# Five-tile score rows in two equal products, a 64-row remainder stacked to 128 partitions, and shifted first slots

**Trace summary.** One profiled execution on the slowest core, in us unless ns is written; L12 is line 12 of the kernel. 1 busy time (PEld: TensorE's weight loads), 2 busy tenths in 40 slices (PEclk: granted clock), 3 DMA queues, 4 the chain that ended last, 5 costly groups with the idle time before them and its releaser, 6 DMA issues.

```text
span 722.0 us, 14347 instructions
## 1 busy us (share of the span) xinstructions
PE 669.3 (93%) x4838; PEld 580.7 (80%) x4838; DVE 498.6 (69%) x918; ACT 409.0 (57%) x847; POOL 344.2 (48%) x334
## 2 busy tenths in 40 slices
PE   3979998699999998899959999999999999998998
PEld 3658887488999987678848889988898899887887
DVE  3485773499788872458766878878888878836563
ACT  5335554465666623425567777777777777721440
POOL 5246644334344340338855365748475665634210
PEclk9788999999999999999979999999999999999999
DMA  4006000691000000000000000000000000310001
GB/s 163 1 20 275 2 3 2 201 224 58 0 0 0 0 2 0 1 0 1 1 0 1 16 16 31 15 15 15 15 15 15 29 7 22 123 40 1 1 7 52
DMA packets 9674, 25.08 MB, mean 35 GB/s; under 512 B 3424, under 2 KB 7136, under 8 KB 8928
## 3 DMA queue, kind: packets, MB, share of 16 engines
q1 hardware_dynamic: 9632, 24.51, 10.8%
HBM read 23.40 MB, written 1.11 MB: 34 GB/s over the span
## 4 chain that ended last, share of the span: by engine, by line
PE 81%; DVE 9%; ACT 4%; issue 3%; POOL 1%; DMA 1%; SPq 0%; DVEq 0%; ACTq 0%; POOLq 0%
PE PS L153 11%; PE PS L154 10%; PE PS L155 10%; PE PS L863 9%; PE PS L850 6%; PE PS L845 6%; PE PS L846 5%; PE PS L876 5%; PE PS L874 5%; PE PS L597 2%; PE PS L304 2%; PE PS L771 2%; PE PS L849 1%; PE PS L209 1%; PE PS L317 1%
## 5 line engine op out<-in xcount | busy, mean ns | idle before, releaser
L888 DVE TENSOR_TENSOR PTL<-PS,PTH 128x512 fp32r<-128x512 f32 x192 | 100.3, 551 | 24.1 <-ACT PTH L883 24.0
L933 DVE TENSOR_REDUCE RT<-PS 128x1 f32<-128x1024 f32 (+7 forms) x128 | 96.5, 754 | 21.6 <-PE PS L850 19.5
L927 ACT ACTIVATE P<-PS,RT 128x1024 f32<-128x1024 f32 (+7 forms) x128 | 95.5, 751 | 18.4 <-DVE RT L933 17.5
L883 ACT CAST PTH<-PS 128x512 fp32r<-128x512 f32 x192 | 83.9, 484 | 32.8 <-PE PS L863 32.7
L845 PE MATMUL PS<-KH,QH 128*128 128x512 f32 x192 | 73.3, 382 | 7.0 <-DVE KL L1560 6.0
L863 PE MATMUL PS<-IDF,P 128*128 128x128 f32 x576 | 76.7, 273 | 0.1
L850 PE MATMUL PS<-KH,QL 128*128 128x512 f32 x192 | 72.4, 377 | 0.0
L863 PEld LDWEIGHTS PS<-IDF,P 128*128 128x128 f32 x576 | 65.7, 140 | 5.2 <-ACT P L927 0.4
L846 PE MATMUL PS<-KL,QH 128*128 128x512 f32 x192 | 67.3, 350 | 0.0
L874 PE MATMUL PS<-PTH,KVHL 128*128 128x512 f32 x192 | 66.4, 350 | 0.9 <-DVE QT L946 0.5
L570 DVE SCALAR_TENSOR_TENSOR X<-PS,CMB,X 128x256 f32<-128x256 f32 x160 | 65.4, 476 | 0.0
(11 more groups left out here) (269 smaller groups left out, 1845.9 us busy)
## 6 DMA issues: line engine op xcount, KB each, us to landing
RLB<-sums SPq DMA_DIRECT2D x16, 256.0 KB, 3.3
WO<-in_wo SPq DMA_DIRECT2D x1, 3072.0 KB, 29.3
UP<-in_up SPq DMA_DIRECT2D x1, 2560.0 KB, 9.7
DOWN<-in_down SPq DMA_DIRECT2D x1, 2560.0 KB, 15.4
WQN<-in_wqn SPq DMA_DIRECT2D x1, 1536.0 KB, 6.4
WV<-in_wv SPq DMA_DIRECT2D x1, 1536.0 KB, 13.9
GU<-in_gu SPq DMA_DIRECT2D x1, 1536.0 KB, 7.4
X<-in_x SPq DMA_DIRECT2D x2, 512.0 KB, 4.0
```

Of the source, the lines that this page charges most:

```text
L888: nc.vector.tensor_tensor(PTL[:, n % 4, cols], pt_bank(n), f(PTH[:, n % 4, cols]), ALU.subtract)\
L927: nc.scalar.activation(p_rows(tt)[:, 0:(tt + 1) * P], s_view(i), ACT.Exp, bias=NM[:, c:c + 1], accum_out=LS[:, c:c + 1]).then_inc(sem("a_p ...
L933: nc.vector.tensor_reduce(NM[:, c:c + 1], s_view(i), axis=AX.X, op=ALU.max, negate=True).then_inc(sem("a_m"), 1)
```

**Timings so far.**

| what | value |
|---|---|
| time, median of 3 runs (lowest to highest) | 725.24 us (724.01 to 726.54) |
| profiled execution, its own time | 723.73 us |
| its span in the trace | 722.0 us |
| PE (matmul) busy | 669.3 us, 93% |
| DVE busy | 498.6 us, 69% |
| ACT busy | 409.0 us, 57% |
| POOL busy | 344.2 us, 48% |
| share of PE in the chain that ended last | 81% |

**Task.**

```python
x = x + _L0_attn_ref(_layernorm(x))        # 16 heads, squared causal scores
x = x + _L0_ffn_ref(_layernorm(x))         # shared and 16 routed experts
x = x + _L1_attn_ref(_layernorm(x))        # causal softmax, 16 heads
x = x + _L1_ffn_ref(_layernorm(x))

# _L1_attn_ref, per head
scores = jnp.einsum('bthd,bshd->bhts', q, k) * scale
scores = jnp.where(causal[None, None], scores, jnp.finfo(scores.dtype).min)
probs = jax.nn.softmax(scores, axis=-1)

# _L1_ffn_ref, INTER = 704 = 5 * 128 + 64
g = jnp.einsum('th,ih->ti', xf, gate_w) * gate_s
u = jnp.einsum('th,ih->ti', xf, up_w) * up_s
hdn = jax.nn.silu(g) * u
out = jnp.einsum('ti,hi->th', hdn, down_w) * down_s
```

**Patch.** Unit 3, the row of five tiles (640 keys), is made as two chunks of 320 columns at the start of two banks, where it was 512 and 128 columns in a row; its maximum and its exponential read the two pieces. In the down product the last 64 inner rows get their low parts stored in partitions 64 to 127 beside their high parts, with the weights' rows given twice and the low weights cleared there, so two products of 128 rows stand where three of 64 rows stood. The first four token tiles run their first five blocks before any of them runs the last. In the first layer's attention every slot of the ring moves two banks on.

```diff
@@ -261,7 +261,7 @@
         YT_BANK = 4
 
         def ring(step, k):
-            return (SLOTS * step + k) % 4
+            return (SLOTS * step + k + 2) % 4
 
         def slot_end(step, k):
 
@@ -805,11 +805,24 @@
         def unit_tile(i):
             return NT - 1 - i
 
+        def s_chunks(i):
+
+            keys = (unit_tile(i) + 1) * P
+            if i == HIGH - 1:
+                return [(0, keys // 2), (keys // 2, keys)]
+            return [(n0, min(keys, n0 + 512)) for n0 in range(0, keys, 512)]
+
+        def s_part(i, n):
+            n0, n1 = s_chunks(i)[n]
+            return PS[:, 2 * (i % 2) + n if i < HIGH else i - HIGH, 0:n1 - n0]
+
         def s_view(i):
 
             keys = (unit_tile(i) + 1) * P
             if i < HIGH:
                 b = 2 * (i % 2)
+                if i == HIGH - 1:
+                    return PS[:, b:b + 2, 0:keys // 2]
                 return PS[:, b:b + 2, :].rearrange("p b n -> p (b n)")[:, 0:keys]
             return PS[:, i - HIGH, 0:keys]
 
@@ -837,11 +850,10 @@
 
             if prev := back(h, i, (3, 2, 2, 2, 2, 3, 3, 4)[i], NT):
                 pe.wait_ge(sem("a_p"), 8 * prev[0] + prev[1] + 1)
-            s, tt = s_view(i), unit_tile(i)
+            tt = unit_tile(i)
             keys = (tt + 1) * P
-            for n0 in range(0, keys, 512):
-                n1 = min(keys, n0 + 512)
-                o = s[:, n0:n1]
+            for n, (n0, n1) in enumerate(s_chunks(i)):
+                o = s_part(i, n)
                 nc.tensor.matmul(o, QH[:, p, tile(tt)], KH[:, p, n0:n1], start=True, stop=False)
                 nc.tensor.matmul(o, QH[:, p, tile(tt)], KL[:, p, n0:n1], start=False, stop=False)
                 if n1 == keys:
@@ -924,13 +936,16 @@
                 act.wait_ge(sem("a_t"), GROUPS * (h - 1) + GROUPS)
             tt = unit_tile(i)
             c = NT * p + tt
-            nc.scalar.activation(p_rows(tt)[:, 0:(tt + 1) * P], s_view(i), ACT.Exp, bias=NM[:, c:c + 1],
+            dst = p_rows(tt)[:, 0:(tt + 1) * P]
+            if i == HIGH - 1:
+                dst = dst.rearrange("p (b n) -> p b n", b=2)
+            nc.scalar.activation(dst, s_view(i), ACT.Exp, bias=NM[:, c:c + 1],
                                  accum_out=LS[:, c:c + 1]).then_inc(sem("a_p"), 1)
 
         def a_max(dve, h, p, i):
             dve.wait_ge(sem("a_s"), 8 * h + i + 1)
             c = NT * p + unit_tile(i)
-            nc.vector.tensor_reduce(NM[:, c:c + 1], s_view(i), axis=AX.X, op=ALU.max, negate=True).then_inc(sem("a_m"), 1)
+            nc.vector.tensor_reduce(NM[:, c:c + 1], s_view(i), axis=AX.XY if i == HIGH - 1 else AX.X, op=ALU.max, negate=True).then_inc(sem("a_m"), 1)
 
         def a_out_low(act, h, block):
 
@@ -1154,8 +1169,25 @@
         def ff_lo(dve, k, n):
             dve.wait_ge(sem("ff_hh"), 2 * k + n + 1)
             r, cols = slice(0, ff_gate_up(k, n)[2]), slice(512 * n, 512 * n + 512)
-            nc.vector.tensor_tensor(HTL[r, k, cols], HT[r, k, cols], f(HTH[r, k, cols]), ALU.subtract)\
+            lo = HTL[r, k, cols] if k < NF - 1 else HTH[LAST:P, k, cols]
+            nc.vector.tensor_tensor(lo, HT[r, k, cols], f(HTH[r, k, cols]), ALU.subtract)\
                 .then_inc(sem("ff_hl"), 1)
+
+        def ff_down(pe, tt, parts):
+
+            for k in parts:
+                if tt == 0:
+                    pe.wait_ge(sem("ff_hl"), 2 * k + 1)
+                if tt == 4:
+                    pe.wait_ge(sem("ff_hl"), 2 * NF)
+                if k == NF - 1:
+                    nc.tensor.matmul(PS[:, tt, 0:D], HTH[:, k, tile(tt)], DNWH[:, k, :], start=False, stop=False)
+                    last = nc.tensor.matmul(PS[:, tt, 0:D], HTH[:, k, tile(tt)], DNWL[:, k, :], start=False, stop=True)
+                else:
+                    last = mm3(PS[:, tt, 0:D], (HTH[:, k, tile(tt)], HTL[:, k, tile(tt)]), (DNWH[:, k, :], DNWL[:, k, :]),
+                               start=(k == 0), stop=False)
+            if NF - 1 in parts:
+                last.then_inc(sem("ff_y"), 1)
 
         FF_STEPS = [(k, n) for k in range(NF) for n in range(2)]
 
@@ -1582,6 +1614,8 @@
             ln_dve(dve, 3, LN3_BANKS, x3)
             dve.wait_ge(sem("dnw_split"), 1)
             nc.vector.tensor_tensor(DNWL[:], DNW[:], f(DNWH[:]), ALU.subtract).then_inc(sem("dnw_split"), 1)
+            dve.wait_ge(sem("dnw_split"), 2)
+            nc.vector.memset(f(DNWL[LAST:P, NF - 1, :]), 0.0).then_inc(sem("dnw_split"), 1)
             dve.wait_ge(sem("ld_ds"), 16)
             for i, step in enumerate(FF_STEPS):
                 ff_gate(dve, *step)
@@ -1746,16 +1780,14 @@
             ln_pe(pe, 3, LN3_BANKS, 3)
             for k in range(NF):
                 ff_up(pe, k)
-            pe.wait_ge(sem("dnw_split"), 2)
+            pe.wait_ge(sem("dnw_split"), 3)
             pe.wait_ge(sem("ff_h"), 2 * (NF - 1))
-            for tt in range(NT):
-                for k in range(NF):
-                    if tt % 4 == 0:
-                        pe.wait_ge(sem("ff_hl"), 2 * k + 1 if tt == 0 else 2 * NF)
-                    r = slice(0, LAST if k == NF - 1 else P)
-                    last = mm3(PS[:, tt, 0:D], (HTH[r, k, tile(tt)], HTL[r, k, tile(tt)]), (DNWH[r, k, :], DNWL[r, k, :]),
-                               start=(k == 0), stop=(k == NF - 1))
-                last.then_inc(sem("ff_y"), 1)
+            for tt in range(4):
+                ff_down(pe, tt, range(NF - 1))
+            for tt in range(4):
+                ff_down(pe, tt, (NF - 1,))
+            for tt in range(4, NT):
+                ff_down(pe, tt, range(NF))
 
 
 def rope_tables():
@@ -1823,6 +1855,7 @@
     a["gsus"] = gsus.reshape(2, NF, P).transpose(2, 0, 1)
     dn = z((pad, D), np.float32)
     dn[:FI] = i["L1_ffn_down_w"].T
+    dn[FI:] = dn[FI - LAST:FI]
     a["dnw"] = dn.reshape(NF, P, D).transpose(1, 0, 2)
     a["ds"] = np.broadcast_to(i["L1_ffn_down_s"], (P, D))
     return {k: np.ascontiguousarray(v) for k, v in a.items()}
```

**Predicted.** The prediction took the matmul engine to set the time in the down product and the sixteen heads' score rows. Its terms, 4.3 + 1.3 = 5.6 us, took 725.2 to 719.6 us, range 718.0 to 721.8.

**Effect.** Faster: a run takes 1.0% less time than it did.

| | before | after |
|---|---|---|
| time, median (lowest to highest) | 725.86 us (724.01 to 726.54, 4 runs) | 716.88 us (716.71 to 721.36, 4 runs) |
| profiled execution: its own time, span | 723.73 us, 722.0 us | 716.76 us, 715.0 us |
| first to last start of the score products (high keys by high queries) | 374.6 to 628.8 us: 254.2 us | 374.6 to 626.0 us: 251.4 us |
| first to last start of the down product | 698.25 to 718.64 us: 20.39 us | 695.49 to 711.68 us: 16.19 us |

The ratio of after to before is 0.9895, 95% interval 0.9852 to 0.9938: faster, by about 1% and clear of the spread of the runs. The forecast was 719.6 us, with a range of 718.0 to 721.8 us; the median lies 1.1 us under the range.

A forecast was written before the change was run, and what follows sets the result against it.

The forecast's parts named there:

- Down product: End of the kernel: eight tiles at 0.49 us less, 3.9 us, plus about 0.4 us of wait; 4.3 us, all on the path.
- the first tile's wait: Down product, first tile: standing still from about 700.04 to 700.57 us for the last low part goes, about 0.4 us.
- Score rows: Sixteen attention heads, five-tile row: a third of the excess over the column price goes, 0.08 us a head, 1.3 us.
- Maximum and exponential: Attention, five-tile row: both read as many elements as before; nothing counted.
- the rival that had the maximum double: Attention: maximum over two pieces doubles from 0.82 us, all on the path, 13.2 us more, 732.8 us; slower given 0.02.
- The moved banks of the first layer: First layer's attention: the moved banks release nothing that an engine waits for; 0.
- the attention term: The 1.3 us counted for the score rows of sixteen heads, 0.08 us a head.
- the starting figure: Whole kernel: the time before the change, taken as 725.2 us, from which the forecast subtracted its 5.6 us.

**Why the time fell, and which step of the forecast was short.**

The main cause: the matmul engine (PE) has next to no slack in either stretch (busy 125.97 of the 126 us from 500 to 626 us before, and in the down product idle in one wait of 0.37 us), and the change takes bubbles, starts that come later than the even pitch, out of its row of products, 4.2 us in the down product at the end (from 20.39 to 16.19 us between its first and last start) and 2.8 us in the attention's score rows (from 254.2 to 251.4 us). Together that is the 7.0 us by which the two profiled executions differ (722.0 and 715.0 us).

**Down product: right, forecast 4.3 us, measured 4.2 us.** The forecast said that products of 64 rows among products of 128 break the pitch of 0.12 us from start to start on their way in and out, that one product a tile goes, and that the first tile's wait goes with the new order. The parts were tried in two runs. With the last block run over 128 rows, zeros below, and nothing else changed, the stretch fell by 2.62 us with not one product fewer: that is the price of the breaks behind the first tile's wait, fourteen changes of height at about 0.19 us (two steps of 0.20 to 0.23 us instead of two of 0.12), 2.66 us by this count. With the new order alone, twelve 64-row products in a row kept the 0.12 us pitch, and 1.58 us went. What is left between 17.77 us (full height) and 16.19 us (the change) is 1.58 us: eight products of 0.12 us are 0.96, and the first tile's wait with the slow start behind it, 0.87 us for two steps in the full-height run (701.39 to 702.26 us) where the pitch would take 0.24, is 0.63. The terms add up to 1.59. The forecast's 4.3 us counted a way out of the 64 rows for all eight tiles; the last tile has none.

The Trainium skill, "TensorEngine Tiling (Array Packing)", section "Tiling Modes", says that a change of the tiling mode drains the engine, while a change of tile in the same mode does not. The trace fits the first half: each change between 64 and 128 rows cost 0.19 us, and products of one height followed each other every 0.12 us; that PE drains there was not seen as such, and no run here bears on the second half.

**Score rows: the cause was right, the term was too small.** The forecast took the row from its first product to the start of the next value product, 1.20 us, found 0.24 us above the price of its columns, and counted a third of that, 0.08 us a head and 1.3 us in all, for the narrow products. Measured were 0.17 us a head and 2.8 us in all. Two things were missed. The row itself fell to 1.09 us, nearly half of the excess and not a third. And the bubble does not end with the row: the value product behind the last narrow product kept PE for 0.29 us, and keeps it for 0.23 us now, 0.06 us that the measured piece of timeline left out because it ended at that product's start. What the forecast expected to stay did stay: the first product behind the transposes is still 0.10 us over its columns (0.25 us for 320), and the one behind the mask 0.05 us.

That the narrow chunk is the cause, and not the layout by halves, shows in two runs with the rest of the kernel as before: rows of 320 and 320 columns took 2.6 us out of the stretch, and rows of 384 and 256 columns, side by side over the border of two banks, took out the same 2.6 us. In the old row the products of 128 columns stand 0.11 us apart in three cases, where 128 columns at 256 per 0.12 us would be 0.06. The weight loads in the trace before fit this: behind narrow products they begin 0.11 us apart (511.19, 511.30, 511.41, 511.52 and 511.63 us), in neither trace's row closer than 0.10 us, so it is taken that the load and not the columns sets the pace there, and that a wide product covers the load. This part is argued: a load by itself was not varied. A Trainium skill page bears on this: "TensorE: Matmul & The Clock Gate", section "Back-to-back issue gap", says that the spacing of matmuls is set by weight load and matmul together, and gives about 81 ns at 128 columns and 131 ns at 512. The trace fits the rule; the figures here were 0.11 us and 0.23 us, and the measurement decides.

**Maximum and exponential: right.** The forecast counted nothing for reading two pieces of two banks. The maximum took 820 ns after 824, the exponential 796 ns both times, so the rival that had the maximum double fell.

**The moved banks of the first layer: right as far as the traces go.** The forecast counted 0, and both traces reach the first score product at 374.6 us. The shift was not run by itself.

**The rest of the miss: the medians.** The medians differ by 9.0 us, the traces by 7.0. Taken from the 725.2 us that the forecast started from, 7.0 us would have given 718.2 us, just inside the range; that is no merit of the attention term, which was half of what was measured. The other 1.4 us come of the starting figure: the execution whose trace was read (723.73 us) was faster than the four behind the median of before, and the one after (716.76 us) is at its median. The clock goes with this. At a mean granted clock of 0.969 the kernel before took 723.6 to 724.6 us in five executions and the kernel after 716.7 and 716.8 us in two; at 0.962 they took 727.7 to 728.6 us in seven and 721.4 us in one. At one clock the difference is thus near 7 us, and the larger one of the medians fits a mix of clocks; it is not shown, as for four executions behind the median of before (725.86 us) no clock is on record.

**What to carry to other kernels.**

Where a matmul engine runs without a pause, look at the starts, not at busy times or counts of columns: each place where the pitch breaks is a cost, and a small product costs more beside itself than in itself. Cut a row so that no chunk is shorter than the pace of the weight loads (here 0.06 us of columns against 0.11 us), fill a short contraction up to the full height (best with work that would need a product of its own, as the low parts here), or put the short ones together. When sizing a bubble, measure to the next start that is back on the even pitch, not to the end of the changed instructions.

**What the runs showed of the hardware beside this.**

The granted clock of PE differed between executions in code that was the same. Windows of the first layer's last step, granted clock in the third column from the end (1.00 is 2.4 GHz, 0.50 is 1.2 GHz), of the kernel before:

```profile
122.00:124.00 2.00, 1.06 (x40) 1.09 (x44) 0.00 (x0) 0.18 (x1) 1.74 (x5) 1.00 0.00 0
126.00:128.00 2.00, 0.42 (x4) 0.18 (x2) 1.89 (x7) 0.00 (x0) 0.00 (x0) 1.00 0.00 0
```

The same windows of the kernel with rows of 384 and 256 columns, whose edit lies 250 us behind this stretch:

```profile
122.00:124.00 2.00, 1.28 (x25) 1.31 (x29) 0.00 (x0) 0.00 (x0) 1.66 (x4) 0.50 0.00 0
126.00:128.00 2.00, 2.00 (x12) 1.41 (x5) 0.69 (x1) 0.00 (x0) 0.00 (x0) 0.50 0.00 0
```

In both, PE was mostly idle from about 120 us to the start of this work, at the end for masks made on POOL (busy 0.67 and 0.44 us of the 2 us from 120 to 122 us); in one the clock then stayed at 2.4 GHz, in the other it fell to 1.2 GHz. Of the six traces three ran this work at 1.00 and three at 0.50. The step's 68 products that took 3.02 us at the higher clock (122.94 to 125.96 us) took 5.65 us at the lower (122.72 to 128.37 us), 2.6 us for the same work. An edit worth less than that is read from its own stretch of a trace, not from one total.
